# A two-layer graph network on one core: edges loaded in columns, setup spread over other engines, x also loaded transposed

## The chip, the cores and the metric

One NeuronCore of one Trainium2 chip runs the whole program. Five engines work side by side: TensorE (PE, matmul, with its weight loads as PEld), VectorE (DVE), ScalarE (ACT), GpSimd (POOL) and SyncE (SP, here only a queue for transfers). The metric is the device time of one execution in microseconds (us); lower is better.

## The reference, cut to what matters

There are 50,000 nodes with 128 features each, and 75,000 edges sorted by `dst`: 25,000 drawn ones and one self-loop for each node.

```python
# layer 0, with dst, src = edge_index[1], edge_index[0] as stacked here
h = x @ W_neigh.T + b_neigh
e = concat([h[src], abs(h[dst] - h[src])]) @ W_edge.T + b_edge
s = (h + segment_sum(e, dst)) / max(count(dst), 1)
z = concat([x, s]) @ W_lin.T + b_lin
x = layernorm(x + z)
# layer 1
deg = in-degree with one more loop; w = deg[row]**-0.5 * deg[col]**-0.5
agg(h) = segment_sum(w * h[row], col)
H_hp = relu(h_hp - agg(h_hp)); H_lp = relu(agg(h_lp)); H_i = relu(x @ W_i.T + b_i)
x = layernorm(x + sigmoid gates of each H times H)
```

In the reference the first layer's segments run over the first row of the stacked edges and the gathers over the second; the kernel handles both directions by one table each.

## The kernel before

The program is one `build` with a block of code for each engine. Engines meet only through semaphores (`wait_ge`, `then_inc`). It runs in five stages.

1. **Front.** SP loads 18 weight and bias tensors (`wload`, lines 425 to 434) and then the edges in nine transfers (`eload`, lines 439 to 441): `src`, `dst` and `dst` shifted by one, each in a natural layout, 128 consecutive edges to a partition row. DVE turns them into floats (lines 763 to 772), prepares weights (776 to 797) between matmuls of PE, and PE transposes the edges so that edge number runs down the partitions (1421 to 1423). DVE copies them back (802 to 804) and works out ten fields for each edge in 588 columns (`NCP`), lines 805 to 844. POOL checks the order of the edges (604 to 611) and splits the bias into three bf16 parts (`bias_p`, 615 to 628).
2. **Place.** 147 steps of four columns: DVE writes a one-hot `place_oh` (851), ACT stages values `step_v` (1779) and PE multiplies (1439), ACT copies `fields` out of PSUM (1785). `place_oh` has two buffers. There are five blocks of up to 32 steps; after each, PE transposes the fields (1462), DVE copies them (877) and PE folds them (1468).
3. **Sort.** The drawn edges are now dense in 200 columns (`ND`). For each column DVE ranks and writes one-hots, POOL writes `src_oh` (638) and ahead of it a one-element operation on `spare` (637) that takes the wait, ACT writes `hi_oh` and `lo_oh` (1820, 1821) and PE counts and scatters (1501, 1520 to 1523). `src_oh` has four buffers. Then POOL raises `dinv`, 392 columns, to the power -0.5 in one operation (647), while DVE makes the gather tables `idx0`, `loc0` (924 to 998) and `idx1`, `loc1` (1027 to 1042) and, once `dinv` is there, `sdeg`, `epsdeg` and `statT` (1079 to 1086). SP writes `statT` to DRAM and loads it back replicated as `locb` (461, 471).
4. **Layer 0** (L0), 98 groups (`NG`) of four tiles of 128 nodes. POOL gathers neighbour rows `gx` by indirect transfers (686); SP loads `xg`; PE transposes both (1598, 1604), ACT copies them out as `xT` and `gxT`, and PE does the products (1613 to 1654). POOL raises the variances to the power -0.5 (694). Rows go out to `h1_scratch` and `h2_scratch`.
5. **Layer 1** (L1), the same 98 groups over those rows.

PE runs an L0 step in the order payloads(g), transposes(g+1), differences(g+1), z_x(g), edge_products(g+1), scatter(g). A branch `general` handles input that breaks the assumptions; it is not taken here.

## Time and profile before

| | |
|---|---|
| time before, median of 3 runs | 1955.48 us (1954.82 to 1958.91) |
| profiled execution, its own time | 1955.86 us |
| its span in the trace | 1954.1 us |
| PE, DVE, POOL, ACT busy | 1703.4, 1601.5, 1339.8, 1265.7 us |
| transfers | 194.66 MB, mean 100 GB/s |

The profile is of one execution. Busy time is the time in which an engine has an instruction under way; DMA share is the mean busy share of the core's 16 transfer engines; PEclk is the clock that TensorE was granted as a share of full speed.

### The profile page before, as it was taken

How to read it: one execution, taken by the hardware profiler on the slowest of the kernel's cores; microseconds unless marked ns; L12 is line 12 of the kernel's file. 1: busy time of each engine (PE TensorE's matmuls, PEld its weight loads, DVE VectorE, ACT ScalarE, POOL GpSimd, SP SyncE). 2: the span in 40 equal slices, each digit the busy share in tenths (PEclk: the TensorE clock that was granted, in tenths of full speed). 3: DMA queues.
4: the chain of work that ended last, by engine and by line, in shares of the span. 5: the costliest groups of instructions: out<-in, count | busy, mean ns of one | idle time of the engine just before them, and what ended most of it. 6: DMA issues, size and time to landing. Idle time of an engine off the chain costs nothing.

```text
span 1954.1 us, 50234 instructions
## 1 busy us (share of the span) xinstructions
PE 1703.4 (87%) x11764; PEld 1377.5 (70%) x11764; DVE 1601.5 (82%) x7668; ACT 1265.7 (65%) x3786; POOL 1339.8 (69%) x1620
## 2 busy tenths in 40 slices
PE   2345899940999999999999999699999999999996
PEld 1233455520888888888888888588888888888885
DVE  5988899991677777777777777599999999999997
ACT  0243466630566666666666666488888888888887
POOL 6200577799677777777777775578888888888883
PEclk9999999975999999999999999799999999999998
DMA  1000000000456666666665664444444444444442
GB/s 29 0 0 1 1 0 0 0 11 14 110 139 145 137 147 136 145 137 141 135 147 138 142 138 117 109 129 127 130 129 130 132 132 132 132 132 130 128 127 78
DMA packets 352596, 194.66 MB, mean 100 GB/s; under 512 B 29295, under 2 KB 344821, under 8 KB 352562
## 3 DMA queue, kind: packets, MB, share of 16 engines
q1 hardware_dynamic: 327474, 168.42, 33.8%
q0 software_dynamic: 25088, 25.85, 6.4%
q8 instruction: 13, 0.21, 0.0%
q14 instruction: 21, 0.17, 0.0%
HBM read 142.65 MB, written 77.10 MB: 112 GB/s over the span
## 4 chain that ended last, share of the span: by engine, by line
PE 63%; DVE 15%; ACT 8%; issue 7%; POOL 4%; DVEq 1%; DMA 1%; SPq 1%; ACTq 1%; POOLq 0%
PE psum L1640 8%; ACT sort_area L1943 6%; PE psum L1501 5%; PE psum L1725 5%; PE psum L1613 4%; PE psum L1654 4%; PE psum L1626 4%; PE psum L1629 4%; PE psum L1620 4%; PE psum L1718 4%; PE psum L1711 3%; POOL dinv L647 3%; DVE nat_area L1279 3%; DVE sort_area L1290 3%; DVE place_oh L851 2%
## 5 line engine op out<-in xcount | busy, mean ns | idle before, releaser
L686 POOL DMA_INDIRECT gx<-h_scratch,gidx x392 | 435.8, 1112 | 118.3 <-issue 97.5
L686 POOL DMA_INDIRECT gx<-in_x,gidx x392 | 400.2, 1021 | 122.9 <-issue 105.1
L1932 ACT ACTIVATE sort_area<-psum,gates 128x128 f32<-128x128 f32 x1176 | 313.8, 398 | 3.2
L1279 DVE SCALAR_TENSOR_TENSOR nat_area<-psum,vec 128x128 f16<-128x128 f32 x1176 | 255.5, 285 | 0.5 <-PE psum L1725 0.4
L638 POOL TENSOR_SCALAR src_oh<-iota,sort_s 128x128 f16<-128x128 f32 x200 | 126.5, 633 | 152.6 <-ACT sort_s L1812 152.6
L1738 PE MATMUL psum<-sort_area,ident 128*128 128x512 f32 x392 | 186.5, 599 | 6.5 <-ACT sort_area L1932 6.5
L1838 ACT ACTIVATE s1T<-psum 128x512 f32<-128x512 f32 x196 | 117.2, 598 | 70.9 <-PE psum L1629 52.0
L1711 PE MATMUL psum<-oh,gx 128*128 128x128 f32 x784 | 152.7, 277 | 3.6 <-DMA gx<-h_scratch,gidx 3.6
L1718 PE MATMUL psum<-own,h1g 128*128 128x128 f32 x784 | 152.6, 277 | 0.0
L1838 ACT ACTIVATE hd<-psum 128x512 f32<-128x512 f32 x98 | 58.5, 597 | 138.6 <-PE psum L1620 138.6
L1838 ACT ACTIVATE xT<-psum 128x512 f32<-128x512 f32 x147 | 95.4, 649 | 78.2 <-PE psum L1598 68.5
L1013 DVE TENSOR_TENSOR oh<-iota,loc 128x512 f32<-128x512 f32 x98 | 67.9, 693 | 88.3 <-PE psum L1654 88.3
L1845 ACT ACTIVATE p<-psum,rc 128x128 f32<-128x128 f32 x392 | 111.7, 368 | 41.4 <-PE psum L1654 41.4
L1725 PEld LDWEIGHTS psum<-wk,xT 128*128 128x128 f32 x784 | 103.5, 193 | 45.9 <-issue 45.9
L1654 PEld LDWEIGHTS psum<-s1T,oh 128*128 128x128 f32 x784 | 102.9, 192 | 46.4 <-issue 46.4
L1725 PE MATMUL psum<-wk,sort_area 128*128 128x128 f32 x784 | 113.1, 287 | 18.0 <-DVE sort_area L1290 15.5
L1779 ACT COPY step_v<-chunk_v 128x40 f16 (+1 forms) x147 | 38.2, 261 | 132.6 <-DVE place_oh L851 70.6
L1820 ACT ACTIVATE hi_oh<-rank_oh,sort_f 128x128 f16<-128x128 f16 x200 | 78.8, 394 | 67.8 <-DVE rank_oh L961 67.7
L1711 PEld LDWEIGHTS psum<-oh,gx 128*128 128x128 f32 x784 | 119.8, 193 | 3.9 <-issue 3.9
L1725 PEld LDWEIGHTS psum<-wk,sort_area 128*128 128x128 f32 x784 | 94.9, 191 | 35.9 <-DVE sort_area L1290 35.9
L1718 PEld LDWEIGHTS psum<-own,h1g 128*128 128x128 f32 x784 | 120.0, 193 | 0.0
L726 POOL TENSOR_TENSOR rstd_o<-vare,minus_half 128x4 f32<-128x4 f32 x98 | 103.2, 1053 | 23.3 <-DVE vare L1331 21.0
(398 smaller groups left out, 5006.6 us busy)
## 6 DMA issues: line engine op xcount, KB each, us to landing
h_scratch<-h2g SPq DMA_DIRECT2D x97, 258.0 KB
xg<-in_x SPq DMA_DIRECT2D x97, 256.0 KB
h_scratch<-h1g SPq DMA_DIRECT2D x97, 256.0 KB
h1g<-h_scratch SPq DMA_DIRECT2D x97, 256.0 KB
out<-sort_area SPq DMA_DIRECT2D x97, 256.0 KB
h2g<-h_scratch SPq DMA_DIRECT2D x49, 258.0 KB
locb<-rows_scratch SPq DMA_DIRECT2D x98, 128.0 KB
sort_area<-h_scratch SPq DMA_DIRECT2D x48, 258.0 KB
```

The lines of the kernel that those rows point to most:

```text
L638: nc.gpsimd.tensor_scalar(src_oh[:, c, :], iota[:], sort_s[:, s, c, 1:2], None, ALU.is_equal).then_inc(s_src, 1)
L686: nc.gpsimd.indirect_dma_start(out=gx[:, s, t, 0:width], out_offset=None, in_=table, in_offset=bass.IndirectOffsetOnAxis(ap=gidx[:, s, t:t ...
L1279: last = v.scalar_tensor_tensor(dot_junk[:, k, t, :], bank(2 + 3 * s + k)[:, t * P:(t + 1) * P], 0.0, vec[:, k * D:(k + 1) * D], ALU.max, ...
L1640: mm(psum[:, 3072 + 256 * t:3072 + 256 * (t + 1)], xT[s][:, t, :], wz[:], start=False, stop=True, skip_group_check=True)
L1654: last = mm(z2(t), oh[:, s, t, :], pay[:, t, :], start=False, stop=True, skip_group_check=True)
L1711: mm(o, gx[:, s, t, :], oh[:, s, t, :], start=(t == 0), stop=True, skip_group_check=True)
L1718: last = mm(o, h1g[:, s, t, :], own2[:], start=False, stop=True, skip_group_check=True)
L1725: last = mm(bank(2 + 3 * s + k)[:, t * P:(t + 1) * P], src[:, t, :], wk[:, k, :], start=(t == 0), stop=True, skip_group_check=True)
L1738: last = mm(bank(2 + 3 * s), ident[:], ay[:, k].rearrange("p t n -> p (t n)"), start=(k == 0), stop=(k == 1))
L1838: return a.activation(dst, bank(b).rearrange("p (t n) -> p t n", t=TG), func)
L1932: last = a.activation(ay[:, k, t, :], bank(2 + 3 * s + k)[:, t * P:(t + 1) * P], ACT.Relu, scale=gates[:, k, t:t + 1])
L1943: last = a.activation(outg[:, s, t, :], total[s][:, t, :], ACT.Identity, bias=shift_o[:, s, t:t + 1], scale=rstd_o[:, s, t:t + 1])
```

## The change

The edges come first on SP and ACT, from arrays that already lie in columns (`in_src_columns`, `in_dst_columns`, `in_dst_next_columns`, laid out ahead of the launch), with a small load of the first `dst` of each chunk of 128; the natural layout, its conversion and its transposes go. The order check becomes two absolute sums on ACT and a product of `ones` on PE. The weights' copies move from DVE to ACT, `wk_in` and `bcolw` to POOL. `place_oh` gets four buffers. POOL raises `dinv` in pieces of 12 columns, one per eight columns of the sort, and the last 92 after it. DVE's tables are shortened; what layer 1 needs is done between the first five steps of layer 0. In layer 0 `xT` is loaded from `in_xT`, a transposed copy of x, also laid out ahead of the launch, and PE's transposes of `xg` and ACT's copies go; `xg` itself is still loaded.

```diff
-        place_oh = sb("place_oh", [P, 2, CB, P], f16)
...
+            full = NC - 1
+            sp.wait_ge(zeroed, 3)
+            sp.dma_start(d_i[:, 0:full], dstc_d[:, :]).then_inc(eload, 16)
+            sp.dma_start(dn_i[:, 0:full], nextc_d[:, :]).then_inc(eload, 16)
+            sp.dma_start(d_i[0:E % P, full:NC], dst_d[full * P:E].rearrange("(p o) -> p o", o=1)).then_inc(eload, 16)
+            sp.dma_start(dn_i[0:E % P - 1, full:NC], dst_d[full * P + 1:E].rearrange("(p o) -> p o", o=1)).then_inc(eload, 16)
...
-            sp.wait_ge(zeroed, 3)
...
+            sp.wait_ge(consts, 3)
+            for g in (0, 1):
+                for a, b in group_parts(x_d, g, xg[:, g]):
+                    sp.dma_start(b, a).then_inc(xl[g], 16)
...
+            def l0_loadT(g, s):
+                to = xT[s].rearrange("p t n -> p (t n)")
...
+                    sp.dma_start(to, xT_d[:, bass.ds(g * (P * TG), P * TG)]).then_inc(xTl[s], 16)
...
+
...
                 if not (whole and g < 2):
-                    l0_store(g - 2, s)
+                    sp.wait_ge(h1_rdy, g - 1)
+                    for a, b in group_parts(h1_d, g - 2, h1g[:, s]):
+                        sp.dma_start(a, b).then_inc(h1_st[s], 16)
+                if not (whole and g + 2 >= NG):
+                    sp.wait_ge(z_ps, g + 1)
+                if not (whole and g < 2):
+                    sp.wait_ge(h2_rdy, g - 1)
+                    for a, b in group_parts(h2_d, g - 2, h2g[:, s]):
+                        sp.dma_start(a, b).then_inc(h1_st[s], 16)
+                if not (whole and g + 2 >= NG):
+                    l0_loadT(g + 2, s)
                 if not (whole and g + 3 >= NG):
...
-            nc.gpsimd.memset(s_raw[:], N).then_inc(zeroed, 1)
...
+            nc.gpsimd.memset(d_i[:, NC - 1:NCP], N).then_inc(zeroed, 1)
...
+            pool.wait_ge(wload, 16 * 18)
+            for k in range(3):
+                nc.gpsimd.tensor_scalar(wk_in[:, k, 0:D - 1], w1[:, k, 1:D], w1[:, k, 0:1], None, ALU.subtract)
+            nc.gpsimd.tensor_copy(wk_in[:, :, D - 1], bcol[:, 2:5]).then_inc(wk_rdy, 1)
+            nc.gpsimd.tensor_copy(bcolw, bcol[:, 0:2].unsqueeze(2).broadcast_to([P, 2, P])).then_inc(bcol_w, 1)
...
+                    if c % 2 == 0 and not (isinstance(i, int) and i == 0):
+
+                        pool.wait_ge(s_done, CB * i + (c + 2 - CB))
                         nc.gpsimd.tensor_tensor(spare[0:1, c:c + 1], ones[0:1, 0:1], ones[0:1, 0:1], ALU.add)
                     nc.gpsimd.tensor_scalar(src_oh[:, c, :], iota[:], sort_s[:, s, c, 1:2], None, ALU.is_equal).then_inc(s_src, 1)
...
+            RW = 12
+            rounds = ND // CB // 2
...
+            def roots(at, n):
+                return nc.gpsimd.tensor_tensor(dinv[:, at], dinv[:, at], minus_half[:, 0:1].broadcast_to([P, n]), ALU.pow)
...
             for i in range(2):
                 src_onehots(i, i)
-            with pool.Fori(1, ND // CB // 2) as i:
+            pool.wait_ge(deg_rdy, 1)
+            roots(slice(0, RW), RW)
+            with pool.Fori(1, rounds) as i:
                 for s in range(2):
                     src_onehots(2 * i + s, s)
-
-            pool.wait_ge(deg_rdy, 1)
-            nc.gpsimd.tensor_tensor(dinv[:], dinv[:], minus_half[:, 0:1].broadcast_to([P, NT]), ALU.pow).then_inc(dinv_rdy, 1)
+                roots(bass.ds(i * RW, RW), RW)
+            roots(slice(rounds * RW, NT), NT - rounds * RW).then_inc(dinv_rdy, 1)
...
-            dve.wait_ge(eload, 16 * 9)
-            v.tensor_copy(s_nat, s_raw[:])
-            v.tensor_copy(d_nat, d_raw[:])
-            v.tensor_tensor(step_n, dn_raw, d_raw[:], ALU.subtract).then_inc(nat, 1)
...
-            for k in range(3):
-                v.tensor_scalar(wk_in[:, k, 0:D - 1], w1[:, k, 1:D], w1[:, k, 0:1], None, ALU.subtract)
-            v.tensor_copy(wk_in[:, :, D - 1], bcol[:, 2:5]).then_inc(wk_rdy, 1)
-            v.tensor_copy(bcolw, bcol[:, 0:2].unsqueeze(2).broadcast_to([P, 2, P])).then_inc(bcol_w, 1)
...
-            dve.wait_ge(wT_ps, 1)
-            v.tensor_copy(wnT[:], bank(4)[:, 0:D])
-            v.tensor_tensor(wz[:, 0:D], bank(4)[:, D:2 * D], ident[:], ALU.add)
...
-            v.memset(d_i[:, NC:NCP], N)
-            v.memset(last[:, NC:NCP], 0.0)
...
-            L(v.tensor_copy(d_i[:, 0:NC], bank(2, 2)[:, 0:NC]))
+            dve.wait_ge(eload, 16 * 6)
+            v.memset(self_gap[:, NCP:NCP + 1], 0.0)
+            v.tensor_tensor(last, dn_i, d_i[:], ALU.subtract)
+            L(v.tensor_tensor(self_gap[:, 0:NCP], s_i[:], d_i[:], ALU.subtract))
+            v.tensor_copy(self_gap[0:1, NCP:NCP + 1], d_i[0:1, 0:1])
+            v.tensor_tensor(self_gap[:, 0:NCP], self_gap[:, 0:NCP], last, ALU.mult).then_inc(order_rdy, 1)
             L(v.tensor_tensor(tmp_i[:], iota_i[:], d_i[:], ALU.subtract))
             L(v.tensor_scalar(tmp2_i[:], tmp_i[:], 7, None, ALU.arith_shift_right))
...
+            L(v.tensor_copy(c0_col[:, 0, :], b0_i[:, 2]))
+            v.tensor_scalar(t0_col[:, 1, :], t0_col[:, 0, :], 1.0, None, ALU.add)
...
-            L(v.tensor_scalar(okv[:], bank(5)[:, 511:512], 0.5, None, ALU.is_lt))
+            L(v.tensor_tensor(first[:], rcol[:], bank(2, 2)[:, 0:NCP], ALU.subtract))
...
+            L(v.scalar_tensor_tensor(okv[:], bank(3)[:, 511:512], 0.5 * P * NCP + 0.5, okv[:], ALU.is_lt, ALU.mult))
+            v.tensor_scalar(badsum[:, 0:1], okv[:], -1.0, 1.0, ALU.mult, ALU.add)
             L(v.scalar_tensor_tensor(last[:], last[:], okv[:, 0:1], valid[:], ALU.mult, ALU.mult))
...
-                n2 = steps // 2
+                n4 = steps // 4
                 if b == 0:
-                    place_step(0, 0)
-                    place_step(1, 1)
-                with dve.Fori(1 if b == 0 else 0, n2) as i:
-                    for s in range(2):
-                        dve.wait_ge(placed, 2 * i + (at + s - 1))
-                        place_step(2 * i + (at + s), s)
-                at += 2 * n2
-                if steps % 2:
-                    dve.wait_ge(placed, at - 1)
-                    place_step(at, at % 2)
...
+            v.tensor_scalar(occ[:], bank(1)[:, 0:NT], 0.5, None, ALU.is_gt)
+            L(v.tensor_scalar(slot_f[:], bank(2)[:, 0:NT], -float(HALF), None, ALU.add))
+            L(v.scalar_tensor_tensor(slot_f[:], bank(1)[:, 0:NT], float(2 * HALF), slot_f[:], ALU.mult, ALU.add))
+            L(v.tensor_scalar(slot_i[:], slot_f[:], 0.0, None, ALU.max))
+            v.tensor_scalar(slot_j[:], slot_i[:], 127, None, ALU.bitwise_and)
+            L(v.tensor_scalar(slot_k[:], slot_i[:], 7, None, ALU.arith_shift_right))
+            v.scalar_tensor_tensor(loc0[:], slot_j[:], 1.0, occ[:], ALU.add, ALU.mult)
+            L(v.scalar_tensor_tensor(slot_f[:], slot_k[:], -float(OOB), occ[:], ALU.add, ALU.mult))
             dve.wait_ge(bad_ps, 2)
             L(v.tensor_scalar(okv[:], bank(0)[:, 0:1], 0.5, None, ALU.is_lt))
+            v.tensor_scalar(loc0[:], loc0[:], okv[:, 0:1], -1.0, ALU.mult, ALU.add)
+            v.tensor_scalar(idx0[:], slot_f[:], okv[:, 0:1], float(OOB), ALU.mult, ALU.add).then_inc(stat_rdy, 1)
             L(v.tensor_scalar(badsum[:, 0:1], okv[:], -1.0, 1.0, ALU.mult, ALU.add))
...
+            def table1_values():
+                dve.wait_ge(both_sb, 2)
+                L(v.tensor_tensor(pair_d, both[:, 0], both[:, 1], ALU.subtract))
+                L(v.tensor_tensor(pair_d, pair_d, upper[:].unsqueeze(1).broadcast_to([P, 3, NT]), ALU.mult))
...
+            def degree_scales():
+                dve.wait_ge(dinv_rdy, 1)
+                L(v.tensor_scalar(slot_f[:], n_in[:], self_n[:, 0:1], None, ALU.add))
+                L(v.tensor_tensor(sdeg[:], slot_f[:], dinv[:], ALU.mult))
+                L(v.tensor_scalar(epsdeg[:], slot_f[:], EPS, None, ALU.mult))
...
+            for g, more_setup in enumerate((table1_values, degree_scales, table1_pieces, table1_slots)):
                 l0_step(g, g % 2, g // 2 + 2, None)
-            with dve.Fori(2, NG // 2 - 2) as i:
+                more_setup()
+            l0_step(4, 0, 4, 32)
+            table1_rows()
+            l0_step(5, 1, 4, 32)
+            with dve.Fori(3, NG // 2 - 2) as i:
...
+            pe.wait_ge(t_ready, 1)
+            wide_mm(2, row0[:], rcol)
+            wide_mm(0, row0[:], td).then_inc(t0_ps, 1)
+            pe.wait_ge(order_sums, 1)
+            mm(bank(3)[:, 510:512], ones[:], order_sum[:], start=True, stop=True).then_inc(bad_ps, 1)
...
+            def place_step(i, s4):
+                s = s4 % 2
...
-                if not (isinstance(g, int) and g == 0):
-                    pe.wait_ge(xT_sb, g)
-                for t in range(TG):
-                    last = nc.tensor.transpose(bank(0)[:, t * P:(t + 1) * P], xg[:, s, t, :], ident[:])
-                last.then_inc(xT_ps, 1)
...
-
-                pe.wait_ge(xT_sb, g + 1)
+            def z_x(g, s, half):
+
+                pe.wait_ge(xTl[s], 16 * (g // 2 + 1) if half is None else half * 16)
...
+            act.wait_ge(zeroed, 4)
+            act.dma_start(s_i[:, 0:NC - 1], srcc_d[:, :]).then_inc(eload, 16)
+            act.dma_start(s_i[0:E % P, NC - 1:NC], src_d[(NC - 1) * P:E].rearrange("(p o) -> p o", o=1)).then_inc(eload, 16)
+            for b in range(NB):
+                n = min(P, NC - 1 - b * P)
+                act.dma_start(d0_i[0:n, b:b + 1], dstc_d[0:1, b * P:b * P + n].rearrange("o k -> k o")).then_inc(fload, 16)
...
+            act.wait_ge(order_rdy, 1)
+            a.activation(abs_junk[:, 0:NCP + 1], self_gap, ACT.Abs, accum_out=order_sum[:, 0:1])
+            a.activation(abs_junk[:, NCP + 1:2 * NCP + 1], last, ACT.Abs, bias=minus_half[:, 0:1],
+                         accum_out=order_sum[:, 1:2]).then_inc(order_sums, 1)
...
+            act.wait_ge(wT_ps, 1)
+            a.copy(wl2T[:], bank(4)[:, 2 * D:3 * D])
...
-            def l0_xT(g, s):
-                act.wait_ge(xT_ps, g + 1)
-                if not (isinstance(g, int) and g < 2):
-                    act.wait_ge(z_ps, g - 1)
-                copy4(xT[s], 0).then_inc(xT_sb, 1)
```

## Rows read from the trace of the kernel before

**Rows 1.** Busy time of each engine by stage: stretch, its length, busy (count), clock, DMA share, GB/s
```profile
0.00:41.60 41.60, 10.41 (x39) 8.18 (x39) 17.52 (x37) 1.28 (x1) 25.80 (x48) 1.00 0.13 35
71.94:188.80 116.86, 56.86 (x678) 38.87 (x678) 101.98 (x172) 51.33 (x294) 0.00 (x0) 1.00 0.00 0
211.40:413.80 202.40, 201.97 (x1198) 105.19 (x1195) 200.29 (x847) 133.67 (x451) 157.99 (x397) 1.00 0.00 0
413.80:489.00 75.20, 5.78 (x22) 4.13 (x22) 29.90 (x63) 1.19 (x2) 70.26 (x9) 0.53 0.06 17
489.00:1240.00 751.00, 733.16 (x5084) 648.21 (x5084) 547.95 (x2352) 485.36 (x1175) 515.10 (x576) 0.99 0.59 137
```

**Rows 2.** Chain that ended last, in L0: start, us, what
```profile
606.33 0.44 PE psum L1598 x4
...
613.79 0.44 PE psum L1598 x4
```

**Rows 3.** Timeline of the front: start, us, instruction, idle before and its releaser
```profile
5.13 3.91 DVE L754 CAST iota<-tmp_i 128x128 f32<-128x128 int32 x1 [5.13 <-POOL e_i L566]
...
8.01 0.94 POOL L575 MEMSET h1g<- 128x1024 f32 x1
...
18.49 0.49 DVE L763 CAST nat_area<-s_raw 128x640 f32<-128x640 int32 x1 [8.45 <-DMA s_raw<-in_src]
...
41.61 0.76 DVE L802 CAST s_i<-psum 128x586 int32<-128x586 f32 x1 [3.38 <-issue]
...
51.50 1.60 DVE L815 TENSOR_TENSOR sort_area<-sort_area 128x588 f32<-128x588 f32 x1
...
59.54 0.63 POOL L628 TENSOR_SCALAR s2T<-bias_mask 128x1 f32<-128x1 f32 x1
...
60.80 0.76 DVE L829 SCALAR_TENSOR_TENSOR in<-sort_area 128x588 f32<-128x588 f32 x1
...
71.94 1.29 DVE L851 TENSOR_TENSOR place_oh<-iota,sort_area 128x512 f16<-128x512 f32 x2
```

**Rows 4.** Transfers of the first 60 us in 40 slices of 1.5 us
```profile
GB/s 0 135 199 17 2 1 177 182 27 178 20 17 0 0 0 0 0 0 0 5 0 0 0 0 0 0 0 0 0 0 0 0 0 0 0 0 0 0 5 0
```

**Rows 5.** Timeline of VectorE in the place stage
```profile
124.56 19.35 DVE L851 TENSOR_TENSOR place_oh<-iota,sort_area 128x512 f16<-128x512 f32 x30 [1.68 <-PE psum L1439]
```

**Rows 6.** Groups of VectorE, 72 to 190 us: busy us, mean ns, idle before
```profile
L851 DVE TENSOR_TENSOR place_oh<-iota,sort_area 128x512 f16<-128x512 f32 x147 | 94.1, 687 | 8.2 <-PE psum L1439 7.0
```

**Rows 7.** Timeline of GpSimd in the sort
```profile
300.58 0.18 POOL L637 TENSOR_TENSOR spare<-ones 1x1 f32<-1x1 f32 x1 [0.44 <-PE psum L1523]
...
301.48 0.69 POOL L638 TENSOR_SCALAR src_oh<-iota,sort_s 128x128 f16<-128x128 f32 x1
...
308.63 0.18 POOL L637 TENSOR_TENSOR spare<-ones 1x1 f32<-1x1 f32 x1 [0.43 <-PE psum L1523]
```

**Rows 8.** Line 726: count, shortest/median/longest ns, first and last start
```profile
L726 POOL TENSOR_TENSOR rstd_o<-vare,minus_half x98: 1006/1044/1325, 1264.3 to 1948.2; 128x4 f32<-128x4 f32 x98
```

**Rows 9.** Timeline between the sort and L0
```profile
412.80 62.87 POOL L647 TENSOR_TENSOR dinv<-dinv,minus_half 128x392 f32<-128x392 f32 x1
...
427.08 0.76 DVE L1027 TENSOR_TENSOR sort_area<-sort_area 128x1176 f16<-128x1176 f16 x1
...
436.60 0.36 DVE L1042 TENSOR_SCALAR idx<-slot_f 128x392 int32<-128x392 f32 x1
...
475.87 1.29 POOL L686 DMA_INDIRECT gx<-in_x,gidx  x1 [0.21 <-issue]
...
482.91 1.12 PE L1604 MATMUL psum<-ident,gx 128*128 128x128 f32 x4 [1.50 <-DMA gx<-in_x,gidx]
...
489.07 0.69 DVE L1143 TENSOR_TENSOR dT<-sort_area,psum 128x512 f32<-128x512 f32 x1 [2.24 <-PE psum L1613]
```

**Rows 10.** Waits from 600 to 1200 us: who for whom, us in total, times, longest
```profile
POOL spare L684 <- DVE gidx L1008: 77.7, 74, 1.1
...
PE psum L1620 <- DVE dT L1143: 1.0, 1, 1.0
```

More of the change, by code:

```diff
@@ L201, in build @@
         ohT = sb("ohT", [P, TG, P])
-        xT = [sb("xT", [P, TG, P])[:], sort_area[:, 3072:3584].rearrange("p (t n) -> p t n", t=TG)]
+        xT = [sb(f"xT{s}", [P, TG, P])[:] for s in range(2)]
         dT = sb("dT", [P, TG, P])
@@ L320, in build @@
         oh_rdy = sem("onehots_ready")
-        xT_ps = sem("l0_xT_ready")
         trans = sem("l0_transposed")
-        xT_sb = sem("l0_xT_copied")
+        xTl = [sem(f"l0_xT_loaded{s}") for s in range(2)]
         ohT_rdy = sem("l0_onehotT_ready")
@@ L568, in _ @@
             nc.gpsimd.memset(minus_half[:], -0.5)
+            nc.gpsimd.memset(bias_p[:], 0.0)
+            nc.gpsimd.memset(bias_f[:], 0.0)
+            nc.gpsimd.memset(ones_row[:], 1.0)
             nc.gpsimd.memset(all16[:], 1.0)
@@ L1438, in place_step @@
                 for c in range(CB):
-                    last = mm(o[:, :, c], place_oh[:, s, c, :], step_v[:, s, c, :], start=True, stop=True)
+                    last = mm(o[:, :, c], place_oh[:, s4, c, :], step_v[:, s, c, :], start=True, stop=True)
                 last.then_inc(placed, 1)
@@ L1445, in _ @@
                 steps = n // CB
-                n2 = steps // 2
+                n4 = steps // 4
                 if b == 0:
-                    place_step(0, 0)
-                    place_step(1, 1)
-                with pe.Fori(1 if b == 0 else 0, n2) as i:
-                    for s in range(2):
-                        place_step(2 * i + (at + s), s)
-                at += 2 * n2
-                if steps % 2:
-                    place_step(at, at % 2)
-                    at += 1
+                    for s in range(4):
+                        place_step(s, s)
+                with pe.Fori(1 if b == 0 else 0, n4) as i:
+                    for s in range(4):
+                        place_step(4 * i + (at + s), s)
+                for s in range(4 * n4, steps):
+                    place_step(at + s, s % 4)
+                at += steps
                 pe.wait_ge(p_copied, at)
@@ L1544, in _ @@
                 slots_mm(j, j % (2 * CB))
-            pe.wait_ge(bad_rdy, 2)
+            pe.wait_ge(bad_rdy, 1)
             mm(bank(0)[:, 0:1], ones[:], badsum[:, 3:4], start=True, stop=True).then_inc(bad_ps, 1)
+            pe.wait_ge(stat_rdy, 1)
+            NB4 = -(-NT // P)
+            for b in range(NB4):
+                n = min(P, NT - b * P)
+                last = nc.tensor.transpose(bank(4)[0:n, P * b:P * (b + 1)], loc0[:, b * P:b * P + n], ident[:])
+            last.then_inc(statT_ps, 1)
             pe.wait_ge(flagged, 1)
@@ L1556, in _ @@
                     count_mm(k, False)
-            pe.wait_ge(stat_rdy, 1)
-            NB4 = -(-NT // P)
-            for b in range(NB4):
-                n = min(P, NT - b * P)
-                last = nc.tensor.transpose(bank(4)[0:n, P * b:P * (b + 1)], statT_in[:, b * P:b * P + n], ident[:])
-            last.then_inc(statT_ps, 1)
             with pe.If(general > 0):
@@ L1655, in scatter, with l0_step @@
                 last.then_inc(z_ps, 1)
-            def l0_step(g, s, nxt_half, more=True):
+            def l0_step(g, s, half, nxt_half, more=True):
                 payloads(g)
@@ L1661, in l0_step @@
                     differences(g + 1, 1 - s)
-                z_x(g, s)
+                z_x(g, s, half)
                 if more:
```

290 lines of the change are left out of this document (117 added, 173 removed).

## The prediction

> **What bounds the kernel now.** I first cut the busy times by stage [rows 1] and looked in each for the engine that never rests. No one engine bounds the whole. From 0 to 72 us it is a chain: at 41.6 us no engine has been busy for more than 26 us. From 71.9 to 188.8 DVE is busy 102 of 117 us. In the sort (211.4 to 413.8) PE and DVE are both full and POOL has 158 of 202. From 413.8 to 489 POOL alone works, 70 of 75 us, and the clock falls to 0.53. In L0 PE is full. So I priced each part in its own stage. L1, 714 us, is not touched.
>
> The chain of waits [rows 2] shows L0 as PE work end to end: it returns to L1598 after 7.46 us (606.33 to 613.79), and the first 0.44 us of each round are the four transposes of `xg`. The timelines [rows 3, 5, 7, 9] give the other stages' terms.
>
> **Front.** In the trace the edges have landed at 18.49, but the columns are there only at 41.61, after PE transposed them behind the weights' work, and the first `place_oh` starts at 71.94 [rows 3]. So the chain from columns to place is 30.3 us, and that much has to stay. In the new kernel it starts when DVE is past its constants and the columns are in. DVE's first cast, issued at 5.13, ends at 9.04, 0.09 us behind POOL's last memset (8.95); DVE went idle at 10.04 (18.49 less 8.45). POOL sheds three memsets of 640 columns for four small ones; 1024 columns take 0.94 us, so I take 1.4 us off: DVE free at 8.7. The loads: SP and ACT issue 0.9 MB from about 1.3 us on; transfers reached 199 GB/s in this stretch [rows 4], which makes 4.5 us for them, so 7 to 9. Chain start 8.7.
>
> Its length: three copies out of PSUM (0.76 each by L802) go; two subtractions and a product come at 0.76 each (L829), so nothing net. A reduction of 640 columns goes (-0.7), seven five-column operations come from the part ahead (+1.1) and two tiny ones for `okv` (+0.3). I take 31. First place at 39.7 instead of 71.94: **-32**. PE's and ACT's new work hides: two wide products, then the weights, some 12 us of PE and ACT from about 19 to 31, needed by no one before 39.7. If that cover failed, the place stage would wait at PE, at most by the 23 us between 18.49 and 41.61; that is the upper end.
>
> **Place.** Two operations in a row take 1.29 us [rows 3], one 0.687 [rows 6], so DVE can start one each 0.60 us. Thirty take 19.35 us, 0.645 each, and at a block's end DVE waits 1.68 us for PE [rows 5]. With four buffers DVE writes four ahead while PE folds. I take 0.605 for 147 steps (about -6), and at four seams 1.68 becomes 0.4 (-5): -11. PE and ACT keep up, they are busy 57 and 51 of 117 us [rows 1]. Against this, the bias split on POOL moves. It began when DVE went idle behind the last weight copy, at 38.2 (41.61 less 3.38), and ended at 60.2 [rows 3]; now these 22 us lie from about 31 to 53, under the end of DVE's chain and the start of place. L815, with two inputs in SBUF, took 1.60 us while POOL split the bias, L829 0.76 after it [rows 3]. The old chain paid about 3 us for this; on 25 place operations I take 1 more. **-10**; bounds -12 (no cost) and 0 (the operations in 13 us of place stretched as L815 was, to twice).
>
> The Trainium skill, SBUF — State Buffer, in the part on its two separate sides, says that a DVE operation with two SBUF inputs and a GpSimd operation that reads SBUF exclude one another for their whole length. L815's 1.60 us agrees; by that rule place would lie at the 0 end rather than at -10.
>
> **Sort.** POOL's round of eight columns takes 8.05 us (300.58 to 308.63), set by PE. A pair of columns keeps POOL for 1.59 us (300.58 to 302.17) and then it idles 0.44 [rows 7]. One of two `spare` operations goes (0.17): 1.42, four of them 5.68. The root: 392 columns took 62.87 us [rows 9], four take 1.044 [rows 8]. The line through both has 0.159 us a column, so 12 columns are 2.32 us. Sum 8.0 against 8.05: it fits with nothing to spare. After a root POOL is late by 2.32 less the idle 0.6 of a pair, and gains 0.6 with each pair; the four buffers of `src_oh` cover about 1.9 us, which just holds it. The loop's own overhead is in no row. At 0.1 us a round, PE loses 24 times that: **+2**; bounds 0 and +12 (0.5 us a round).
>
> **Between sort and L0.** The root of 62.87 us (412.80 to 475.67) holds back the first gather, at 475.87 [rows 9]. Now POOL ends the sort with one more root of 12 (2.3) and the last 92 columns, 1.04 + 88 x 0.159 = 15.1, so the first gather comes at 430.4 on the old clock: -45.4. From gather to the first `dT` (489.07) it took 13.2 us, of which 2 to 3 were the replicated rows being late: PE had gathered rows at 482.91. These rows depend on DVE's first table, not on the roots any more. Before, DVE had reached the second table at 427.08; all ahead of it is shortened, so the rows come in time: -3 more. `dT` at 440.7. What is lost: 16 operations of the second table, 427.08 to 436.96, lay under the root for nothing. Now they and three for the degrees come after the first five L0 steps, about 2.4 us each. DVE is busy 548 of 751 us in L0, so it has under 2 us free a step, and 1.4 in a shorter one. Steps 0 and 1 have less DVE work; the others fall behind by about 1 us each: +2.5. **-46**; bounds -49 and -40 (all of the table work on the path).
>
> **L0.** The four transposes go in 97 steps: 0.44 x 97 = 43, of which I leave out the first steps, which are not yet full: **-42**. What could keep the step at 7.46? POOL: it waits at `spare` for `gidx` 1.1 us in each step of the window [rows 10], so it can follow to about 6.4. DVE's `dT`: PE waited once in 80 steps. ACT sheds 0.6 us a step. SP now waits for `z_ps` ahead of the `h2` store; queued behind it are the load of `xT` for g+2, then `locb` and `xg` for g+4, each used nearly two steps later, and `h2g` is written again two steps on. Transfers: 137 GB/s at a share of 0.59 [rows 1] get 262 KB more per 7.03 us, 182 GB/s in all; the front ran at 199 [rows 4]. Bounds -44 and 0.
>
> Sum: -32 - 10 + 2 - 46 - 42 = -128. From the profiled execution's 1955.9 us (span 1954.1 and 1.8 around it, 0.4 above the median shown): **1828 us**.
>
> **Rivals.** (a) *A root locks DVE out.* If DVE's one-hots in the sort stood still during each root, nothing covers it, as DVE is busy 200 of 202 us there [rows 1]: 24 x 2.3 = 55 us come back, 1883. Against it: in the midst of the long root, `idx` of 392 columns took 0.36 us and no row beside it is long [rows 9]. Chance 0.08. (The Trainium skill's rule of exclusion, in the same page's part on who interferes with whom, would make this happen: a GpSimd operation holds the shared ports for its whole length; the 0.36 us speak against it.) (b) *The L0 step stays*, because POOL's gathers slow under more traffic or PE waits for `xT`: 1828 + 42 = 1870. For it: 1.1 us is POOL's only slack. Chance 0.09. (c) *The front gives half*, the edges landing late from many small pieces, or PE busy with weights when place starts: +16 to +23, 1844 to 1851. Chance 0.07. (d) *Slower than before: transfers bind L0.* A step carries 1.02 MB now (137 GB/s x 7.46 us) and 1.28 MB then. Were 150 GB/s the limit, a step would take 8.56 us, and 98 x 1.10 = +108 instead of -42: 1978. It decides below 154 GB/s (1.284 MB in 7.46 + 86/98 us), where the other 86 us are used up. Against it stand the 199 GB/s and the share of 0.59. Chance 0.03. (e) *More than forecast*, a stall gone in L0 that rows hide: under 1806, 0.03.
>
> **Numbers.** The forecast holds with 0.70, its own range 1808 to 1848. The wide range takes in (c) and the partial stalls of sort and place: 1806 to 1858. A change under 0.2% (4 us) can't be told from none here; only (d) and a mishap between give it. Faster 0.96, same 0.01, slower 0.03.
>
> **What would show it.** Place starts near 40 us and lasts about 107; the sort's length stays at 202 to 205 us and POOL is busy over 95% in it; POOL's last root takes 15 us and the first gather comes 17 to 18 us after the last one-hot; `dT` L0 steps are 7.03 us apart. I am wrong if DVE's operations stretch beside POOL, if PE idles before `src_oh` in the sort, or if PE waits for `xT` or `gx` in L0.

## The result and the profile after

The changed kernel takes 1832.4 us (median of 4 runs, 1827.7 to 1834.5), the kernel before 1956.8 in the same comparison: ratio 0.936, 95% interval 0.934 to 0.938, or 124 us less. Forecast were 1828 us and a range of 1806 to 1858. The profiled execution took 1833.45 us, with a span of 1831.7.

To set term against term, the span is cut at instructions that both kernels have: the first `place_oh`, the first and the last reduction of the sort's ranks, the first and the last of the 98 `dT`, the first `uT` of L1. "Rest" is L1 with its end. All kernels of this study stand in the table, since most of the argument is in it; each one below the first two is the changed kernel with an edit (best1 and best2 join several). split_block1 (1823.7 us), xT_twice (1829.9) and memsets_late (1833.3) ran once each, so only their rows are read, not their times.

| us | place starts | place to sort | sort | to first dT | 98 dT | to L1 | rest | span |
|---|---|---|---|---|---|---|---|---|
| before | 71.9 | 139.9 | 199.1 | 78.2 | 725.0 | 33.1 | 706.9 | 1954.1 |
| changed | 37.0 | 134.2 | 201.4 | 29.5 | 688.1 | 34.1 | 707.4 | 1831.7 |
| split_later | 35.7 | 131.1 | 197.4 | 29.8 | 686.5 | 33.3 | 708.2 | 1822.0 |
| split_block1 | 35.3 | 134.1 | 198.9 | 29.6 | 683.4 | 33.7 | 707.0 | 1822.0 |
| two_place | 36.7 | 141.9 | 201.3 | 29.5 | 689.5 | 33.7 | 706.5 | 1839.1 |
| roots_whole | 37.5 | 133.7 | 197.3 | 75.3 | 683.6 | 34.5 | 706.6 | 1868.5 |
| roots_early | 36.7 | 135.0 | 197.6 | 22.6 | 689.0 | 34.2 | 707.6 | 1822.7 |
| rw14 | 36.7 | 135.2 | 205.6 | 23.1 | 686.6 | 34.0 | 707.0 | 1828.2 |
| table_first | 36.7 | 135.2 | 198.4 | 30.4 | 683.9 | 33.8 | 706.7 | 1825.1 |
| xT_on_pe | 37.3 | 133.5 | 197.3 | 30.6 | 724.6 | 34.4 | 706.6 | 1864.3 |
| xT_twice | 37.7 | 133.9 | 197.6 | 29.7 | 689.1 | 33.6 | 706.6 | 1828.2 |
| memsets_late | 36.9 | 135.0 | 202.6 | 29.4 | 687.2 | 33.4 | 707.1 | 1831.6 |
| best1 | 35.6 | 131.2 | 197.3 | 26.5 | 685.7 | 33.7 | 707.6 | 1817.6 |
| best2 | 36.0 | 131.2 | 197.4 | 25.7 | 683.0 | 33.9 | 706.9 | 1814.1 |

So the 122.4 us of the two spans are: front -34.9, place -5.7, sort +2.3, sort to first `dT` -48.7, L0 -36.9, and +1.5 behind it. Edits that leave the sort alone have 197.3 to 202.6 us for it, and edits that leave L0 alone 683.4 to 689.5: differences of 4 to 6 us there, from one execution to the next, are not an edit's doing unless rows inside the stage show it.

The stages after, which answer to [rows 1] (length, busy time of PE, PEld, DVE, ACT, POOL, granted clock, DMA share, GB/s):

```profile
0.00:37.00 37.00, 8.51 (x37) 5.54 (x37) 33.42 (x59) 5.66 (x18) 28.91 (x49) 0.90 0.21 53
37.00:148.30 111.30, 55.37 (x678) 37.78 (x678) 102.88 (x172) 51.50 (x294) 20.51 (x15) 0.50 0.00 0
171.20:376.00 204.80, 204.48 (x1198) 109.66 (x1196) 203.40 (x850) 135.88 (x451) 194.73 (x323) 1.00 0.00 0
...
500.00:1080.00 580.00, 577.20 (x3939) 506.45 (x3938) 447.82 (x1969) 366.96 (x903) 451.65 (x492) 1.00 0.78 186
```

The front is now one chain on DVE, busy 33 of 37 us. POOL is busy in 195 of 205 us of the sort (158 of 202 before). In L0 PE is full at 186 GB/s. The timeline of front and place, answering to [rows 3, 5]:

```profile
4.18 3.80 DVE L770 TENSOR_SCALAR valid<-iota_i 128x588 f32<-128x588 int32 x1
...
8.02 0.77 DVE L774 TENSOR_TENSOR sort_area<-sort_area,d_i 128x588 f32<-128x588 int32 x1
...
35.71 1.23 DVE L825 TENSOR_TENSOR chunk_v<-sort_area,tb 128x588 f16<-128x588 f32 x1
36.98 25.06 DVE L832 TENSOR_TENSOR place_oh<-iota,sort_area 128x512 f16<-128x512 f32 x32
...
40.92 3.92 POOL L623 TENSOR_SCALAR bias_p<-s1T,bias_mask 32x256 bf16<-32x256 bf16 x2
...
67.90 16.95 DVE L832 TENSOR_TENSOR place_oh<-iota,sort_area 128x512 f16<-128x512 f32 x28 [0.47 <-PE psum L1407]
```

Block 0 of place takes 25.06 us for 32 operations, 0.783 each; block 1 has 16.95 for 28, 0.605 each, and its seam is 0.47 instead of 1.68. POOL's bias split (27.55 to 58.5) lies beside the first and not beside the second. The sort and what follows, answering to [rows 7, 9]:

```profile
300.29 0.18 POOL L640 TENSOR_TENSOR spare<-ones 1x1 f32<-1x1 f32 x1 [0.30 <-PE psum L1492]
300.45 1.29 POOL L641 TENSOR_SCALAR src_oh<-iota,sort_s 128x128 f16<-128x128 f32 x2
301.71 2.29 POOL L647 TENSOR_TENSOR dinv<-dinv,minus_half 128x12 f32 x1
...
308.44 0.18 POOL L640 TENSOR_TENSOR spare<-ones 1x1 f32<-1x1 f32 x1 [0.29 <-PE psum L1492]
```
```profile
374.96 17.25 POOL L647 TENSOR_TENSOR dinv<-dinv,minus_half 128x12 f32 x2
...
392.41 1.29 POOL L696 DMA_INDIRECT gx<-in_x,gidx  x1 [0.20 <-issue]
392.85 0.49 DVE L974 TENSOR_SCALAR ohT<-locb,part 128x512 f32<-128x512 f16 x1 [5.13 <-DMA locb<-rows_scratch]
...
402.10 0.69 DVE L1113 TENSOR_TENSOR dT<-sort_area,psum 128x512 f32<-128x512 f32 x1 [8.76 <-PE psum L1576]
```

POOL's round of eight columns is 8.15 us with one idle time of 0.30 in it; the last two roots (12 and 92 columns) take 17.25 us, and the first gather starts 17.4 us behind the last `src_oh`. In L0 the chain of waits comes back to the transposes of `gx` after 7.03 us, where it was 7.46 [rows 2]:

```profile
601.95 0.44 PE psum L1567 x4
...
608.98 0.44 PE psum L1567 x4
```

### The profile page after: what moved, and what is told of

Read it like the earlier page. It is cut to its first block, busy times and chain, and to the rows that moved or that the text cites. A ratio compares the mean times of both kernels' runs of the same rounds, so it can differ in the third digit from the quotient of the medians.

```text
span 1831.7 us, 49184 instructions
## 1 busy us (share of the span) xinstructions
PE 1656.1 (90%) x11360; PEld 1333.9 (73%) x11360; DVE 1570.9 (86%) x7632; ACT 1226.7 (67%) x3705; POOL 1356.0 (74%) x1545
## 4 chain that ended last, share of the span: by engine, by line
PE 51%; DVE 17%; POOL 11%; issue 10%; ACT 8%; DVEq 1%; ACTq 1%; DMA 0%; POOLq 0%; SPq 0%
PE psum L1603 8%; ACT sort_area L1927 6%; POOL src_oh L641 6%; PE psum L1688 5%; PE psum L1617 4%; PE psum L1583 4%; PE psum L1576 4%; PE psum L1589 4%; PE psum L1592 4%; PE psum L1681 4%; PE psum L1674 4%; POOL dinv L647 3%; DVE nat_area L1253 3%; DVE sort_area L1264 3%; DVE place_oh L832 2%
## 5 line engine op out<-in xcount | busy, mean ns | idle before, releaser
L696 POOL DMA_INDIRECT gx<-in_x,gidx x392 | 420.5, 1073 | 118.1 <-issue 92.1
L1603 PE MATMUL psum<-wz,xT 128*128 128x256 f32 x784 | 185.2, 378 | 0.0
L1603 PEld LDWEIGHTS psum<-wz,xT 128*128 128x128 f32 x784 | 148.3, 189 | 30.2
L736 POOL TENSOR_TENSOR rstd_o<-vare,minus_half 128x4 f32<-128x4 f32 x98 | 103.2, 1053 | 23.3 <-DVE vare L1305 21.1
L704 POOL TENSOR_TENSOR rstd_o<-vare,minus_half 128x4 f32<-128x4 f32 x98 | 102.5, 1046 | 21.1 <-DVE vare L1136 18.8
```

The lines of the kernel that those rows point to most:

```text
L696: nc.gpsimd.indirect_dma_start(out=gx[:, s, t, 0:width], out_offset=None, in_=table, in_offset=bass.IndirectOffsetOnAxis(ap=gidx[:, s, t:t ...
L1603: mm(psum[:, 3072 + 256 * t:3072 + 256 * (t + 1)], xT[s][:, t, :], wz[:], start=False, stop=True, skip_group_check=True)
```

## Experiments

**The bias split behind the place stage.**

```diff
             pool.wait_ge(b_rdy, 1)
+            pool.wait_ge(fieldT, NB)
             left = bias_f
```

> The changed kernel, in which POOL begins the bias split only when the last block of place is transposed, at about 148 us instead of 27.5. Theory (POOL's split stretches DVE's operations with two inputs in SBUF): block 0 of place runs at the 0.605 us per operation of the other blocks instead of 0.783, 32 x 0.178 = 5.7 us less, and the last operations of the front (1.17 to 1.23 us beside the split) go back to 0.77, another 2 us: place starts at 35 and the span falls by 7 to 8 us, to about 1824. The split alone takes 18 to 19 us and ends ahead of the sort's first src_oh (172 us). Rival (block 0 is slow for a reason of its own, the start of the pipeline or the TensorE clock that was at half by then): the pitch stays at 0.78 and the span at 1831. Second rival: the split stretches the chain between place and sort instead, and gives 3 to 5 us back there.

Measured: 1824.5 us, ratio 0.934 (0.932 to 0.936). Timeline of DVE, then POOL:

```profile
35.72 19.35 DVE L833 TENSOR_TENSOR place_oh<-iota,sort_area 128x512 f16<-128x512 f32 x32
...
145.90 1.13 DVE L864 CAST sort_area<-sort_area 128x600 f16<-128x600 f32 x1
```
```profile
140.57 0.61 POOL L621 CAST s1T<-bias_f 128x512 bf16<-128x512 f32 x1 [119.64 <-PE psum L1430]
...
142.28 1.81 POOL L624 TENSOR_SCALAR bias_p<-s1T,bias_mask 32x256 bf16<-32x256 bf16 x2
...
159.65 0.25 POOL L632 TENSOR_SCALAR s2T<-bias_mask 128x1 f32<-128x1 f32 x1
```

Block 0 falls to 19.35 us, 5.7 less, and place starts 1.3 us earlier. Both sides had paid: the split takes 19.3 us here instead of 31 (its pair of products 1.81 instead of 3.92). Part comes back: from the last `place_oh` to the sort there are 29.0 us instead of 26.4, with single conversions at 1.13 us where the changed kernel has 0.47. By rows the edit is worth 1.3 + 5.7 - 2.6 = 4.4 us; the other 5.3 of the 9.7 us between the two spans lie in stages that it doesn't touch. The theory held for the place stage (the start came 1.3 us earlier, not 2), and the second rival held too, with 2.6 us.

**The bias split beside block 1** (the wait is for `fieldT`, 1).

> The changed kernel, in which POOL begins the bias split when block 0 of place is done, so that it lies beside block 1. Theory (the stretch follows POOL's split wherever it goes): block 0 runs at 0.605 us per operation and block 1 at about 0.78, the split takes about 30 us instead of the 19.3 that it takes behind the place stage, and the place stage is as long as in the changed kernel, 111 us. Rival (block 0 alone is slow, for the start of the stage or for the TensorE clock): block 1 stays at 0.605 beside the split, and the place stage is 105 us.

Measured in its profile, answering to block 0 and block 1 above:

```profile
35.34 19.35 DVE L833 TENSOR_TENSOR place_oh<-iota,sort_area 128x512 f16<-128x512 f32 x32
...
60.57 22.78 DVE L833 TENSOR_TENSOR place_oh<-iota,sort_area 128x512 f16<-128x512 f32 x28 [0.27 <-PE psum L1408]
```

The stretch moved with the split: 0.605 in block 0, 22.78 / 28 = 0.81 in block 1; the split took 28.9 us. This settles the cause: the stretch follows the split. It rules out the clock too, since the granted clock was 0.50 through the whole place stage here, in the block of 0.605 as in the one of 0.81. No kernel here shows place at the full clock. The row PEclk reads 1.00 there in the kernel before and in memsets_late, but PE's products of 392 columns last 531 ns in this stage in these two as in the others, and 329 in the sort: PE had the lower clock in all.

**Two place buffers.**

```diff
-            def place_step(i, s):
+            def place_step(i, s4):
+                s = s4 % 2
...
-                        dve.wait_ge(placed, 4 * i + (at + s - 3))
+                        dve.wait_ge(placed, 4 * i + (at + s - 1))
                         place_step(4 * i + (at + s), s)
...
```

> The changed kernel with two buffers of place_oh instead of four. Theory (the buffers took the wait for PE out of the pitch): blocks 1 to 3 go back to 0.645 us per operation and the seams to 1.7 us, 115 x 0.04 + 3 x 1.2 = 8 us; block 0, which the split holds at 0.78, hardly changes. Place 8 us longer, 1840. Rival (DVE alone sets the pitch, the buffers do nothing, and the old kernel's 0.645 came from elsewhere): place stays at 111 us.

Measured: 1836.9 us, ratio 0.939 (0.937 to 0.941), an interval that overlaps the changed kernel's; place to sort is 7.7 us longer where 8 were expected, but made up otherwise:

```profile
93.36 18.65 DVE L833 TENSOR_TENSOR place_oh<-iota,sort_area 128x512 f16<-128x512 f32 x30 [1.68 <-PE psum L1410]
```

The seam of 1.68 us is back, but thirty operations take 18.65 us, not 19.35 [rows 5]: 0.02 us of the old pitch went with something else in the change, which no run here names. And 1.2 of the 7.7 us lie in block 0 (26.27 us for its 32), beside the bias split, where four kernels with all four buffers, roots_early among them, also have 1.0 more than the changed kernel. The buffers' own share is about 6.5 us.

**One root behind the sort.**

```diff
-            roots(slice(0, RW), RW)
...
-                roots(bass.ds(i * RW, RW), RW)
-            roots(slice(rounds * RW, NT), NT - rounds * RW).then_inc(dinv_rdy, 1)
+            roots(slice(0, NT), NT).then_inc(dinv_rdy, 1)
```

> The changed kernel with the roots taken out of the sort: one root of 392 columns by POOL after the last src_oh, as in the kernel before. Theory (the roots cost the sort 2.5 us and save 48 at its end): the sort falls from 204.5 to 202 us, the long root takes 62.9 us, the first gather starts 63.1 us after the last src_oh instead of 17.4: 45.6 - 2.5 = 43 us slower, 1875. Rival (a root stops DVE's one-hots in the sort, and the sort was saved by something else): the sort falls by more than 10 us. Rival (the first dT is held by the replicated rows, not by the gather): less than 40 us slower.

Measured: 1872.5 us, ratio 0.958 (0.956 to 0.960). Sort to first `dT` is 75.3 us instead of 29.5, 45.8 more where 45.6 were expected. The whole is 40 us slower, not 43, as the sort is 4.1 us shorter and L0 4.5 shorter in this profile, both within their spread. POOL is busy 137 of 201 us in this sort, 57 less than in the changed kernel (25 roots of 2.3), yet the sort is 197.3 us, as it is in roots_early and xT_on_pe, which have all the roots. So roots of 12 columns inside the sort cost it nothing that stands out from its own spread (8.15 us a round in some executions, 7.96 in others).

**Pieces of 14 columns** (`RW = 14`).

> The changed kernel with pieces of 14 columns instead of 12, which leaves 42 columns for the end. Theory (POOL has 0.3 us idle per eight columns beside pieces of 12): a round's POOL work is 7.85 + 0.32 = 8.17 us, so the sort's round is between 8.15 and 8.3, 0 to 4 us more over 24 rounds; the tail is 7.1 us instead of 15.0, of which some 6.5 reach the first dT: 2 to 6 us less. Rival (POOL, already the bound at 12 columns, lengthens the sort by the whole 0.32 a round): 24 x 0.32 = 7.7 us more, and the sum 1 us slower.

Measured: 1831.2 us, ratio 0.937 (0.935 to 0.938), which can't be told from the changed kernel.

```profile
172.00:380.00 208.00, 204.74 (x1193) 111.59 (x1191) 203.58 (x849) 135.82 (x451) 204.79 (x323) 1.00 0.00 0
```
```profile
307.67 0.18 POOL L640 TENSOR_TENSOR spare<-ones 1x1 f32<-1x1 f32 x1
...
313.41 2.68 POOL L647 TENSOR_TENSOR dinv<-dinv,minus_half 128x14 f32 x1
315.99 0.18 POOL L640 TENSOR_TENSOR spare<-ones 1x1 f32<-1x1 f32 x1
```

POOL never idles; it is the bound, with a round of 8.32 us (307.67 to 315.99). The sort grows to 205.6 us, 4.2 more than in the changed kernel and 7 to 8 more than in the kernels whose sort takes 197 to 199; the first `dT` comes 6.4 us sooner behind it. That is the rival's sum. Of the two sizes tried, this sort carries twelve columns and not fourteen.

**Roots ahead of the sort.**

```diff
+            EW = 72
+            pool.wait_ge(deg_rdy, 1)
+            roots(slice(0, EW), EW)
             for i in range(2):
                 src_onehots(i, i)
-            pool.wait_ge(deg_rdy, 1)
-            roots(slice(0, RW), RW)
+            roots(slice(EW, EW + RW), RW)
...
-                roots(bass.ds(i * RW, RW), RW)
-            roots(slice(rounds * RW, NT), NT - rounds * RW).then_inc(dinv_rdy, 1)
+                roots(bass.ds(i * RW + EW, RW), RW)
+            roots(slice(EW + rounds * RW, NT), NT - EW - rounds * RW).then_inc(dinv_rdy, 1)
```

> The changed kernel, in which POOL raises 72 columns of dinv as soon as they are there (160 us; POOL is idle until 172), then 12 per eight columns as before, so that 32 columns are left at the end of the sort instead of 92. Theory (the tail sets the first gather): the tail is 1.04 + 28 x 0.159 = 5.5 us instead of 15.0 and the first gather comes 9.5 us earlier; the first dT comes only some 6.5 us earlier, because the replicated rows land at 392.85 as before and are late next. The sort starts when it did. 6 us less in all. Rival (the root before the sort makes DVE's operations longer, or the first src_oh late): the sort starts up to 4 us later and 2 us or less are left. Rival (the time from gather to dT is what it was): 9.5 us less.

Measured: 1823.7 us, ratio 0.932 (0.931 to 0.934). There are 25 pieces of 12, so 20 columns were left, not 32. The sort starts when it did and lasts 197.6 us; the first `dT` comes 6.9 us sooner. The chain of waits shows what is late next:

```profile
385.89 3.25 DMA locb<-rows_scratch
389.16 0.50 DVE ohT L976
...
391.89 0.70 DVE dT L1115
```

**x transposed by PE again.**

```diff
-                if not (whole and g + 2 >= NG):
-                    l0_loadT(g + 2, s)
...
+                for t in range(TG):
+                    last = nc.tensor.transpose(bank(0)[:, t * P:(t + 1) * P], xg[:, s, t, :], ident[:])
+                last.then_inc(xT_ps, 1)
...
+                copy4(xT[s], 0).then_inc(xT_sb, 1)
...
```

> The changed kernel with x transposed by PE and copied by ACT in layer 0 again, and without the loads of the transposed copy. Theory (PE is the bound of layer 0 and its four transposes cost 0.44 us a step): the step is 7.46 us again, 0.44 x 97 = 42.7 us slower; the table work between the first steps falls under a longer step, which gives about 1 us back: 1874. The gathers, 1073 ns each beside the added traffic, come back to about 1020. Rival (the added loads slow POOL or PE somewhere, so that part of the 42.7 was lost): less than 38 us slower.

Measured: 1867.1 us, ratio 0.955 (0.953 to 0.957); the 98 `dT` take 36.5 us more, not 42.7, and the whole is 35 us slower, so the rival's number held. Its cause, the added loads, is not shown by this, and the next experiment speaks against it. The step is 7.46 us again, so the PE term itself is right. The difference is in what each kernel loses beside its steps: 724.6 - 97 x 7.46 = 1 us here, 688.1 - 97 x 7.03 = 6.2 in the changed kernel. Where these lie is told below, under L0.

**The transposed x loaded twice** (a second load of the same block, into a buffer that nothing reads).

> The changed kernel with each load of the transposed x in layer 0 followed by the same load into a buffer that nothing reads: 262 KB more per step, 1.54 MB in all. Theory (transfers are not the bound, PE is): the step stays at 7.03 us and the traffic rises from about 186 to 220 GB/s; the first to the last dT stays within 5 us of 688. Rival (transfers were about to bind, and the rival that named them decides just above the present load): at a limit of 190 GB/s the step is 8.1 us and the layer 100 us longer; or POOL's gathers, slowed from 1.02 to 1.07 us by the first loads, slow again and hold PE back in some steps: 10 to 40 us longer.

Measured in its profile; the changed kernel's row of this stretch stands above:

```profile
500.00:1080.00 580.00, 575.52 (x3927) 505.04 (x3926) 446.53 (x1962) 365.59 (x901) 451.22 (x490) 1.00 0.87 222
```

At 222 GB/s and a share of 0.87 the 98 `dT` take 689.1 us against 688.1. Transfers do not bind at this load either. The gathers' median is 1075 ns, with one load of xT 1074, without one 998 (xT_on_pe): the first added load slowed them, the second didn't.

**The second table ahead of L0.**

```diff
+            table1_values()
+            table1_pieces()
+            table1_slots()
             l0_onehotT(0, 0, 1)
+            table1_rows()
             l0_differences(0)
...
-            for g, more_setup in enumerate((table1_values, degree_scales, table1_pieces, table1_slots)):
+            for g in range(4):
                 l0_step(g, g % 2, g // 2 + 2, None)
-                more_setup()
+                if g == 1:
+                    degree_scales()
...
```

> The changed kernel with the sixteen operations of the second table done ahead of layer 0's steps (the degree scales stay behind the second step). Theory (they make DVE the bound of steps 3 to 7 for some 3 us, and fit into DVE's idle 5.1 and 8.8 us before the first dT): the first dT stays 26.4 us behind the sort, the time from the first to the last dT falls from 688.1 to 685, 3 us less. Rival (steps 3 to 7 are slow for another reason, gathers or loads that come late at the start): no change in that time. Rival (the first dT comes later by what the table takes, 6 to 7 us): 4 us slower.

Measured: 1829.0 us, ratio 0.935 (0.934 to 0.937). The 4.2 us less in L0 are within its spread, but the steps themselves speak. First the changed kernel, then this one:

```profile
424.05 0.69 DVE L1113 TENSOR_TENSOR dT<-sort_area,psum 128x512 f32<-128x512 f32 x1
431.84 0.69 DVE L1113 TENSOR_TENSOR dT<-sort_area,psum 128x512 f32<-128x512 f32 x1
439.94 0.69 DVE L1113 TENSOR_TENSOR dT<-sort_area,psum 128x512 f32<-128x512 f32 x1
447.92 0.69 DVE L1113 TENSOR_TENSOR dT<-sort_area,psum 128x512 f32<-128x512 f32 x1
```
```profile
419.85 0.69 DVE L1113 TENSOR_TENSOR dT<-sort_area,psum 128x512 f32<-128x512 f32 x1
426.92 0.69 DVE L1113 TENSOR_TENSOR dT<-sort_area,psum 128x512 f32<-128x512 f32 x1
434.12 0.69 DVE L1113 TENSOR_TENSOR dT<-sort_area,psum 128x512 f32<-128x512 f32 x1
441.08 0.69 DVE L1113 TENSOR_TENSOR dT<-sort_area,psum 128x512 f32<-128x512 f32 x1
```

Steps of 7.79, 8.10, 7.98 and then 6.77, 6.63 against 7.07, 7.20, 6.96, 7.10, 7.01: 37.27 - 35.34 = 1.9 us is the table's price, and the first `dT` comes 0.9 later for it. So the time itself, 3 us under the changed kernel's with intervals that overlap, shows no gain from the edit; the rows show about 1 us.

**POOL's memsets behind the constants** (gx, accg, e_rows, h1g).

> The changed kernel with four of POOL's long memsets (gx, accg, e_rows, h1g) moved behind the constants. Theory (the edges land at 7.5 to 8 us, so DVE's long operation beside the memsets costs nothing): the operation on valid takes 1 to 2 us instead of 3.80, DVE then waits for the edges, and the chain starts at 7.6 to 8 instead of 8.02: place starts at most 0.5 us earlier. Rival (DVE, slowed by the memsets, sets the chain's start): the chain starts near 5.5 and place 2 to 2.5 us earlier.

Measured in its profile, the timeline of DVE:

```profile
4.18 1.30 DVE L771 TENSOR_SCALAR valid<-iota_i 128x588 f32<-128x588 int32 x1
6.89 0.85 DVE L775 TENSOR_TENSOR sort_area<-sort_area,d_i 128x588 f32<-128x588 int32 x1 [1.41 <-DMA sort_area<-in_dst]
...
13.96 1.17 DVE L785 CAST sort_area<-tmp_i 128x588 f32<-128x588 int32 x1
...
36.89 1.04 DVE L833 TENSOR_TENSOR place_oh<-iota,sort_area 128x512 f16<-128x512 f32 x1
```

The edges land at 6.89, so DVE, slowed by the memsets, had set the chain's start, by 1.1 us; neither expectation had the size. And it brings nothing: the memsets, now beside the chain, stretch its conversions (1.17 us, 0.47 in the changed kernel), and place starts at 36.9 again.

**Together: best1 and best2.** Both start the split behind place and raise 44 columns between the split and the sort. best1 has the whole second table ahead of L0; best2 has two parts of it ahead of the first one-hot, one before the first `dT` and one behind step 0.

> The changed kernel with the bias split behind the place stage, 44 columns of roots between the split and the sort (POOL was idle 8 us there), which leaves 60 for the end, and the second table ahead of layer 0. Theory (the three causes add): 7 to 8 us from the split, 5.1 from the shorter tail, 3 from the table: 15 us below the changed kernel, 1817. Rival (split, root and table meet on POOL and DVE, and the first src_oh comes late): 8 us or less.

> As best1 (bias split behind place, 44 columns of roots ahead of the sort), with the second table in three parts: its first two ahead of the first one-hot of layer 0, its third between that and the first dT, its last behind step 0. Theory (in best1 the table delayed the first dT, at 390.6, while the gather and the rows were there some 3 us earlier): the first dT comes 23 us behind the sort's end instead of 26.5, the first to last dT stays at 685 or 1 us more, and the span falls from 1817.6 to 1815. Rival (the rows' landing holds dT): the same as best1.

Measured: best1 1819.8 us, ratio 0.931 (0.929 to 0.932); best2 1817.1 us, ratio 0.930 (0.929 to 0.932). Both beat the changed kernel by 0.6%, with intervals apart from its own; they can't be told from each other. (48 columns were left, not 60.) In best1 the table's rows stand in the chain of waits up to the first `dT`. In best2 they don't, and the gathers begin 0.2 us behind the root, as in the changed kernel. But from the first gather to the first `dT` it takes 12.8 us (377.50 to 390.32) where the changed kernel takes 9.7 (392.41 to 402.10). The fourth gather is the slow one: 1.99 us on POOL and 5.55 in the chain of waits, where the changed kernel has 0.99 and 2.43. POOL and the chain, then DVE at the same time:

```profile
367.05 10.26 POOL L648 TENSOR_TENSOR dinv<-dinv,minus_half 128x12 f32 x2
377.50 1.29 POOL L699 DMA_INDIRECT gx<-in_x,gidx  x1 [0.20 <-issue]
...
381.71 1.99 POOL L699 DMA_INDIRECT gx<-in_x,gidx  x1 [0.31 <-issue]
```
```profile
381.71 5.55 DMA gx<-in_x,gidx
```
```profile
381.44 1.38 DVE L998 TENSOR_TENSOR sort_area<-sort_area 128x1176 f16<-128x1176 f16 x1
```

The second table's operations of 1176 columns lie beside the gather. best1 has the same 1.99 us beside the same operation (its L998), table_first has gathers of 1.35 and 1.28 us beside the table, and where no table lies beside the fourth gather it takes 0.99 to 1.00. So moving the table ahead of L0 pays in the gathers. That DVE's table slows POOL's gathers is argued from these places; no run moves the table alone within this stretch.

## Why the prediction was right, and where it was off

**The forecast case came true**, with 1832.4 us where 1828 stood. The rivals are out: (a) a root doesn't lock DVE out (the sort is as long with the roots in it as without, roots_whole), (b) the L0 step is 7.03 us, (c) the front gave all, (d) transfers bind at no load tried, up to 222 GB/s, (e) 1832 is not under 1806.

**Front**, -32 forecast, -34.9 measured. The chain started at 8.0 (8.7 forecast) and took 29.0 us (31). The old chain had the bias split beside it for 18 of its 30 us (41.6 to 60.2), the new one for its last 9; the split's price was in the 30.3 us that I carried over. Set against the same operations in the new chain, where POOL isn't splitting, those from L805 to L827 of the old chain lost 3.8 us (15.4 where the new ones take 11.6); in the new chain the split costs 1.3 (split_later).

**Place**, -10 forecast, -5.7 measured: the one mis-sized term of weight. The buffers gave what was said: without the split, first to last `place_oh` is 102.1 us against 113.4, 11.3 less. But "on 25 place operations I take 1 more" should have been 5.7. Two things were wrong in it. The overlap: the split was taken to keep its 22 us and to lie beside 13 us of place; stretched itself, it took 31 us and lay beside 21.5 (36.98 to 58.52), some 28 operations. The rate: the old chain had lost not about 3 us but 3.8 in 11.6, a third, and by that rate 28 operations of 0.605 us lose 5.6, an estimate that comes close. The single row L815 (1.60 us beside the split, 0.77 alone) would have been far too much. What one `place_oh` pays goes by what POOL does beside it: in the changed kernel and in split_block1 they start 0.6, 0.6, 0.8 us apart beside POOL's products with a constant, 1.08 beside its sums of two tensors and 1.56 beside the difference over 512 columns (`hd`). The exclusion that the Trainium skill states for such pairs (SBUF — State Buffer, on the two sides) points the right way, and the result lies between its end of the range and mine. It does not hold for the whole length here: in split_block1 the split took 28.9 us with 32 place operations beside it, where its 19.3 us of split_later and 32 x 0.605 would fill 38.7 one after the other.

**Sort**, +2 forecast, +2.3 measured, and that they agree is luck. POOL's work in a round was priced at 8.0 us and is 7.85, so twelve columns fit as forecast, and rw14 shows the limit just above. But eight other kernels with the same roots sort in 197.3 to 198.9 us, less than the 199.1 before: the 2.3 us are one execution's, not the roots' price.

**Between**, first `dT` -48.4 forecast, -48.7 measured: first gather 17.4 us behind the last `src_oh`, 92 columns in 15.0 us, the rows 0.4 us behind the first gather's start.

**L0**, -42 + 2.5 forecast, -36.9 measured. The step (7.03 us) and the table's price (1.9) hold. What is missing lies outside the even steps, in two places that the prediction put at nothing. One is the first step: 7.90 us, 7.15 before, and 5.14 to 7.48 in the other kernels. It goes by when the granted clock rises from 0.50 to 1.00. In the changed kernel it is 0.50 until the first `dT` and 0.58 over the 8 us behind it, and the first two products of `dT` take 2.08 us; in best2 it is 0.98 over the 5.2 us from the first `dT`, they take 1.13 and the step 5.14. The other is the 27th, the 55th and the 83rd step, which are long in every kernel of this study. Net of the short steps behind them they cost 3.6 us in the changed kernel and 1.6 before; PE waits for `dT` three times between 500 and 1090 us, 1.4 us at most, where it waited once for 1.0 before [rows 10]. The two places make 1.2 + 2.0 us, and 42.1 (97 x 0.434) - 1.9 - 3.2 = 37.0. The 27th step in the chain of waits of the changed kernel:

```profile
587.92 1.08 POOL gx L696
588.99 3.12 issue
...
595.79 1.06 POOL rstd_o L704
...
597.41 0.70 DVE dT L1113
```

POOL stopped for 3.1 us between two gathers, for a reason that the profile doesn't name; why it comes every 28 steps is open. The root of the row norms is queued behind the gathers on POOL and DVE's `dT` behind that root; the slack that used to cover it is smaller by 0.43 us in each step. In xT_on_pe, with the longer step, the three long steps cost 0.5 us net. Its gathers are shorter too (998 ns against 1074), so how much of this is the step and how much the gathers no run separates.
